# Delaying a LayerNorm's normalisation and projections by one token tile in an eight-core layer kernel

## The chip, the cores and the metric

The kernel runs on 8 cores of one Trainium2 chip. Each core computes a quarter of one of two sequences; the cores don't exchange data. The metric is the time of the slowest core in device microseconds.

## What is computed

The layer adds an attention-like branch and a feed-forward branch to its input. The change lies in the first branch, from `residual = h` to the projections; each of its steps is on every token.

```python
def _L0_attn_ref(hidden_states, in_proj_w, conv_w, conv_b, ln_g, ln_b, fc_w, fc_b, cproj_w, cproj_b, out_w):
    p = hidden_states @ in_proj_w.T              # H 1024 -> 2*I, I 2048
    h, gate = (p[..., :I], p[..., I:])
    gate = jax.nn.silu(gate)
    ...
    h = jnp.transpose(conv, (0, 2, 1)) * gate
    residual = h
    hn = _layernorm(h, ln_g, ln_b)
    m = jax.nn.silu(hn @ fc_w.T + fc_b) @ cproj_w.T + cproj_b
    h = m + residual
    return h @ out_w.T
...
xn = _layernorm(x, axis=-1)
x = x + _L0_attn_ref(xn, ...) + _L0_ffn_ref(xn, ...)
```

## The kernel before

A core holds 2048 tokens. Channels lie on the 128 partitions, tokens on the free axis, in bf16. The stages follow each other: LayerNorm of the input, the feed-forward branch (L419, L488, L542; over 2500 us), the input projection, the grouped convolution, the gate, and then the part that the change touches, for four tiles of `NT` = 512 tokens (`n_nt` = 4); last the output projection (L991) with the sum of the branches.

Each engine's program is written out by hand: a block such as `@block.vector` appends instructions to that engine's stream, and the order of the Python code is the order in each stream. Engines wait for each other through named marks on one counter each (`mark`, `wait`). A PSUM bank is written again only after the mark that `bank_done` stored for it, which `bank_wait` waits for. `IC` is 16 channel chunks of the 2048 inner channels, `HC` is 8 chunks of the 1024 outer ones.

For a tile `nt` the loop at L833 emits:

- **Statistics.** VectorE squares each of 16 chunks (L847) into a ring of two slots. TensorE sums the chunk (L860) and its square (L864) over the partitions with a column of ones, into banks `sb` and `qb`: 0 and 1 for even tiles, 2 and 3 for odd ones. VectorE turns the sums into mean and variance (L883 to L888), ScalarE into the reciprocal root (L898, L900), VectorE into the product `mr` (L907).
- **Broadcast.** TensorE spreads the two rows over the 128 partitions with fp32 matmuls (L918, L920) into `ps_tok[p]`, with `p` = `nt % 2`, and marks `bc_nt`.
- **Normalisation.** For each of 16 chunks VectorE multiplies (L935) and adds (L938), into a ring of two slots, and ScalarE scales and shifts into `rc_t` (L951, mark `hna`). Each of these L951 has a table load ahead of it in ScalarE's stream.
- **Projections**, `emit_fccp(nt - 1)`, for the tile before: the fc projection is 8 blocks of 16 matmuls (L786), each emptied by ScalarE with SiLU (L796); then cproj, 16 blocks of 8 matmuls (L814), each emptied by VectorE (L825). The blocks use banks 0 to 3 in turn, so the fifth fc block (m=4) waits for the first L796. fc waits for `hna` of its tile's last chunk alone.

Behind the loop, at L959, the projections of the last tile follow. The next tile's row arithmetic waits for `bc` of the tile before, since both use the same three rows.

The weights come as fp32 from memory and are cast to bf16 on the way, by DMAs that POOL issues in one fixed order (L609): for each tile 8 fc panels and 16 cproj panels. fc has a ring of two panels and cproj one of two; POOL waits until the matmuls of the panel before in the same slot are done. SP loads the input and stores the output.

Of the kernel before, what the change touches and what calls it, by code (L numbers as in the profile page):

```python
# [10 lines left out]
AF = mybir.ActivationFunctionType  # L11
ALU = mybir.AluOpType
# [9 lines left out]
IC = I // 128  # L22
# [28 lines left out]
def build_program(TOK=2048):  # L51
# [6 lines left out]
    NT = min(512, T)  # L58
    nt_ffn = T // NT
    n_xtiles = TOKH // 128  # L60
    n_nt = TOK // NT
# [55 lines left out]
    f_v = 1536  # L117
# [35 lines left out]
    def hg_t(k, c0, n):  # L153
        return ab[:, RB + k * TOK + c0: RB + k * TOK + c0 + n]

    def rc_t(k, c0, n):
        return ab[:, RB2 + k * TOK + c0: RB2 + k * TOK + c0 + n]
# [36 lines left out]
    def mark(name, ctr, val=None):  # L194
        mk[name] = (ctr, ctr.n if val is None else val)

    def wait(eng, name):
        ctr, val = mk[name]
        _wait_ge(eng, ctr.h, val)
# [192 lines left out]
    def bank_done(bank, name):  # L392
        bank_mk[bank] = name
# [5 lines left out]
    for it in range(NI):  # L399
        c0 = HALO + it * T  # L400

        for m in range(FC):
# [3 lines left out]
            @block.tensor  # L406
            def _(tensor, m=m, it=it, c0=c0):
                w_wait(tensor, f"w12_{it}_{m}")
                for half in range(2):
                    pan = ring(r_w12, m % 2, 2048)[:, half * 1024:(half + 1) * 1024]  # L410
                    pan3 = pan.rearrange("p (kc m) -> p kc m", kc=HC)
                    for t2 in range(nt_ffn):
                        if m == 0:
                            need = (c0 + t2 * NT + NT - 1) // 128
                            wait(tensor, f"evac{need}")
                        bank = 2 * half + t2
                        bank_wait(tensor, bank)
                        for k in range(HC):
                            ins = tensor.matmul(  # L419
                                ps_mm[bank][:, 0:NT], pan3[:, k, :],  # L420
                                xn(k, c0 + t2 * NT, NT),
                                start=(k == 0), stop=(k == HC - 1))
                    mark(f"w{half + 1}_{it}_{m}", s_t, s_t.inc(ins))
                mark(f"w12_{it}_{m}", s_t, s_t.n)
# [349 lines left out]
    def emit_fccp(nt):  # L774
# [55 lines left out]
                bank_done(bank, f"at2e_{nt}_{m}")  # L830
        mark(f"at2nt_{nt}", s_v, s_v.n)

    for nt in range(n_nt):  # L833
        sb, qb = 2 * (nt % 2), 2 * (nt % 2) + 1
        p = nt % 2

        for kc in range(IC):
            @block.vector
            def _(vector, nt=nt, kc=kc):
                if nt == 0:  # L840
                    wait(vector, f"hg_{kc}")
                li = nt * IC + kc
                if li >= 2:
                    pnt, pkc = divmod(li - 2, IC)
                    wait(vector, f"sqc_{pnt}_{pkc}")
                vector.drain()
                ins = vector.tensor_tensor(ring(r_sq, kc % 2, 512)[:, 0:NT],  # L847
                                           hg_t(kc, nt * NT, NT),
                                           hg_t(kc, nt * NT, NT), ALU.mult)
                mark(f"sq_{nt}_{kc}", s_v, s_v.inc(ins))  # L850

            @block.tensor
            def _(tensor, nt=nt, kc=kc, sb=sb, qb=qb):
                if kc == 0:
                    if nt == 0:
                        w_wait(tensor, "ones")
                    bank_wait(tensor, sb)
                    bank_wait(tensor, qb)
                wait(tensor, f"hg_{kc}")
                tensor.matmul(ps_mm[sb][0:1, 0:NT], onesb[:, :],  # L860
                              hg_t(kc, nt * NT, NT),
                              start=(kc == 0), stop=(kc == IC - 1))
                wait(tensor, f"sq_{nt}_{kc}")
                ins = tensor.matmul(ps_mm[qb][0:1, 0:NT], onesb[:, :],  # L864
                                    ring(r_sq, kc % 2, 512)[:, 0:NT],
                                    start=(kc == 0), stop=(kc == IC - 1))
                mark(f"sqc_{nt}_{kc}", s_t, s_t.inc(ins))
                if kc == IC - 1:
                    mark(f"st2_{nt}", s_t, s_t.n)

        mean = af[0:1, f_rows + 0: f_rows + NT]
        rr = af[0:1, f_rows + 512: f_rows + 512 + NT]
        mr = af[0:1, f_rows + 1024: f_rows + 1024 + NT]

        @block.vector
        def _(vector, nt=nt, sb=sb, qb=qb, mean=mean, rr=rr, mr=mr):
            wait(vector, f"st2_{nt}")
            if nt == 0:
                saq_wait_all(vector, LAST_SPILL)
            if nt >= 1:  # L880
                wait(vector, f"bc_{nt - 1}")
            vector.drain()
            vector.tensor_scalar(mean, ps_mm[sb][0:1, 0:NT], inv_n, 0.0,  # L883
                                 ALU.mult, ALU.add)
            vector.drain()
            vector.tensor_tensor(mr, mean, mean, ALU.mult)
            vector.drain()
            ins = vector.scalar_tensor_tensor(rr, ps_mm[qb][0:1, 0:NT], inv_n,  # L888
                                              mr, ALU.mult, ALU.subtract)
            mark(f"var_{nt}", s_v, s_v.inc(ins))  # L890
            mark(f"stat_sb_{nt}", s_v, s_v.n)
            bank_done(sb, f"stat_sb_{nt}")

        @block.scalar
        def _(scalar, nt=nt, rr=rr):
            wait(scalar, f"var_{nt}")
            scalar.drain()
            scalar.activation(rr, rr, AF.Ln, bias=EPS, scale=1.0)  # L898
            scalar.drain()
            ins = scalar.activation(rr, rr, AF.Exp, bias=0.0, scale=-0.5)  # L900
            mark(f"r_{nt}", s_a, s_a.inc(ins))

        @block.vector
        def _(vector, nt=nt, qb=qb, mean=mean, rr=rr, mr=mr):
            wait(vector, f"r_{nt}")
            vector.drain()
            ins = vector.tensor_tensor(mr, mean, rr, ALU.mult)  # L907
            mark(f"rows_{nt}", s_v, s_v.inc(ins))
            bank_done(qb, f"rows_{nt}")

        @block.tensor
        def _(tensor, nt=nt, p=p, rr=rr, mr=mr):
            if nt == 0:
                sload_wait(tensor, "pm")
            wait(tensor, f"rows_{nt}")
            bank_wait(tensor, 4 + 2 * p)
            bank_wait(tensor, 5 + 2 * p)
            tensor.matmul(ps_tok[p][:, 0:NT], pm[:, 0:128], rr,  # L918
                          start=True, stop=True)
            ins = tensor.matmul(ps_tok[p][:, 512:512 + NT], pm[:, 128:256], mr,  # L920
                                start=True, stop=True)
            mark(f"bc_{nt}", s_t, s_t.inc(ins))

        for kc in range(IC):
            @block.vector
            def _(vector, nt=nt, kc=kc, p=p):
                if kc == 0:
                    wait(vector, f"bc_{nt}")
                vs = af[:, f_v + (kc % 2) * 512: f_v + (kc % 2) * 512 + NT]
                li = nt * IC + kc  # L930
                if li >= 2:
                    pnt, pkc = divmod(li - 2, IC)
                    wait(vector, f"hna_{pnt}_{pkc}")
                vector.drain()
                vector.tensor_tensor(vs, hg_t(kc, nt * NT, NT),  # L935
                                     ps_tok[p][:, 0:NT], ALU.mult)
                vector.drain()
                ins = vector.tensor_tensor(vs, vs, ps_tok[p][:, 512:512 + NT],  # L938
                                           ALU.add)
                v = s_v.inc(ins)  # L940
                mark(f"vs_{nt}_{kc}", s_v, v)
                if kc == IC - 1:
                    mark(f"tokbk_{nt}", s_v, v)
                    bank_done(4 + 2 * p, f"tokbk_{nt}")
                    bank_done(5 + 2 * p, f"tokbk_{nt}")

            @block.scalar
            def _(scalar, nt=nt, kc=kc):
                wait(scalar, f"vs_{nt}_{kc}")
                vs = af[:, f_v + (kc % 2) * 512: f_v + (kc % 2) * 512 + NT]  # L950
                ins = scalar.activation(rc_t(kc, nt * NT, NT), vs, AF.Identity,  # L951
                                        bias=params[:, P_LNB + kc:P_LNB + kc + 1],
                                        scale=params[:, P_LNG + kc:P_LNG + kc + 1])
                mark(f"hna_{nt}_{kc}", s_a, s_a.inc(ins))

        if nt >= 1:
            emit_fccp(nt - 1)

    emit_fccp(n_nt - 1)  # L959

    if trunc == "H":
# [148 lines left out]
```

How the kernel before makes its waits and increments, by code:

```python
    def _wait_ge(eng, sem, val):  # L187
        key = (eng.engine, id(sem))
        if _waited.get(key, -1) >= val:
            return
        _waited[key] = val
        eng.wait_ge(sem, val)
# [4 lines left out]
    def wait(eng, name):  # L197
        ctr, val = mk[name]
        _wait_ge(eng, ctr.h, val)
# [8 lines left out]
    def w_wait(eng, key):  # L208
        idx = w_index[key]
        _wait_ge(eng, s_wq[idx % NWQ].h, 16 * (idx // NWQ + 1))
# [74 lines left out]
    def sload_wait(eng, key):  # L285
        idx = s_qidx[key]
        _wait_ge(eng, s_sq[idx % NSQ].h, 16 * (idx // NSQ + 1))
# [13 lines left out]
    def saq_wait(eng, key):  # L301
        idx = s_qidx[key]
        _wait_ge(eng, s_sq[idx % NSQ].h, 16 * (idx // NSQ + 1))
# [1 line left out]
    def saq_wait_all(eng, key):  # L305
        idx = s_qidx[key]
        for r in range(NSQ):
            cnt = (idx - r) // NSQ + 1 if idx >= r else 0
            if cnt > 0:
                _wait_ge(eng, s_sq[r].h, 16 * cnt)
# [273 lines left out]
        @block.gpsimd  # L584
        def _(gpsimd):
            lastblk = {}
            for idx, (key, dst, src, st_el, en_el) in enumerate(wplan):
                r = idx % NWQ
                if idx >= NWQ:
                    gpsimd.wait_ge(s_wq[r].h, 16 * (idx // NWQ))
                if key.startswith("acc_") or key.startswith("xr_"):
                    pre, tc2, half2 = key.split("_")
                    tc2, half2 = int(tc2), int(half2)
# [21 lines left out]
        @block.sync  # L615
# [2 lines left out]
                r = idx % NSQ  # L618
                if idx >= NSQ:
                    sync.wait_ge(s_sq[r].h, 16 * (idx // NSQ))
                if kind == "store":
```

## Time and profile before

| | us |
|---|---|
| median of 2 runs | 3831.8 |
| lowest and highest | 3828.92 and 3834.68 |
| the profiled execution | 3841.92 |
| its span, core 7, the slowest | 3840.2 |
| spans of the 8 cores | 3820.0 to 3840.2 |
| granted TensorE clock, mean | 0.949 to 0.953 of full speed |

The profile is of core 7. Times in its rows are counted from the start of that core's span. A row of the timeline gives an instruction's start and duration, and in brackets how long its engine was idle before it and which engine and tile ended the wait.

### The profile page before, as it was taken

To read this page: it belongs to the slowest core of one execution; us is meant where nothing else is said; L and a number is where in the kernel's file an instruction comes from. 1 tells how busy PE (TensorE), PEld (TensorE's weight loads), DVE (VectorE), ACT (ScalarE), POOL (GpSimd) and SP (SyncE) were. 2 spreads that over 40 slices of the span, in tenths; PEclk is the share of its full clock that TensorE was granted. 3 is DMA by queue.
4 is the path that set the end of the run, shared out by engine and by line. 5 is a ranking of instruction groups with operands and counts; after the bars stand their busy time and mean duration, and the time that the engine had idled before them with its cause. 6 is when DMAs were issued, how large, how long until landed. Compare 5 with 4: busy or idle time off the path is not lost.

```text
span 3840.2 us, 37904 instructions; the slowest of 8 cores (3820.0 to 3840.2 us)
## 1 busy us (share of the span) xinstructions
PE 3272.3 (85%) x14744; PEld 1434.1 (37%) x14744; DVE 548.4 (14%) x996; ACT 888.7 (23%) x1007; POOL 382.4 (10%) x727
## 2 busy tenths in 40 slices
PE   2778999999999988899999999998999746566654
PEld 1333444444444433344444444443444212222221
DVE  3222000000000121100000000002232342231112
ACT  2222111111111003321111111110206771451000
POOL 0000000000000210000000000012000000001222
PEclk9889999999999999999999999999999868889877
DMA  3333444444444453344444444445322123435566
GB/s 87 66 61 61 71 77 77 77 77 77 77 77 76 66 109 63 66 72 77 77 77 77 76 74 77 76 69 92 56 39 39 28 36 57 67 55 88 87 145 157
DMA packets 112144, 284.41 MB, mean 74 GB/s; under 512 B 13281, under 2 KB 37986, under 8 KB 111970
## 3 DMA queue, kind: packets, MB, share of 16 engines
q0 software_dynamic: 100016, 256.19, 40.7%
q1 hardware_dynamic: 11954, 25.80, 2.0%
q8 instruction: 120, 1.97, 0.2%
q14 instruction: 54, 0.44, 0.0%
HBM read 504.54 MB, written 16.78 MB: 136 GB/s over the span
## 4 chain that ended last, share of the span: by engine, by line
PE 80%; DMA 7%; ACT 4%; issue 3%; DVE 3%; DVEq 1%; POOL 0%; ACTq 0%; POOLq 0%; SPq 0%
PE ps_mm L488 46%; PE ps_mm L419 12%; DMA ab<-cprojT 3%; PE ps_mm L656 3%; PE ps_mm L700 3%; PE ps_mm L733 3%; PE ps_mm L542 3%; PE ps_tok L542 3%; PE ps_mm L814 2%; ACT L951 2%; PE ps_mm L786 2%; DMA af<-x 1%; PE ps_mm L991 1%; PE ps_tok L991 1%; DVE ab L448 1%
## 5 line engine op out<-in xcount | busy, mean ns | idle before, releaser
L488 PE MATMUL ps_mm<-ab 128*128 128x512 bf16 x8192 | 1773.3, 379 | 8.0 <-DVE ab L448 4.2
L488 PEld LDWEIGHTS ps_mm<-ab 128*128 128x128 bf16 x8192 | 801.4, 98 | 979.9 <-issue 19.6
L419 PE MATMUL ps_mm<-ab 128*128 128x512 bf16 x2048 | 465.4, 386 | 62.9 <-DVE ab L448 61.9
L502 ACT ACT_TABLE_LOAD x128 | 164.2, 1283 | 810.2 <-PE ps_mm L488 810.2
L527 DVE TENSOR_TENSOR ab<-ab 128x512 bf16<-128x512 bf16 x128 | 54.4, 425 | 1947.5 <-DMA ab<-w3R 1892.8
L502 ACT ACTIVATE ab<-ps_mm,params_s 128x512 bf16<-128x512 f32 x256 | 175.9, 687 | 634.0 <-PE ps_mm L488 632.4
L419 PEld LDWEIGHTS ps_mm<-ab 128*128 128x128 bf16 x2048 | 199.6, 99 | 325.6 <-issue 106.0
L814 PE MATMUL ps_mm<-ab 128*128 128x512 bf16 x512 | 137.4, 423 | 99.6 <-DMA ab<-cprojT 82.4
L786 PE MATMUL ps_mm<-ab 128*128 128x512 bf16 x512 | 140.9, 444 | 79.3 <-ACT ab L796 53.2
L434 ACT ACT_TABLE_LOAD x64 | 82.1, 1283 | 499.0 <-PE ps_mm L419 499.0
L448 DVE SCALAR_TENSOR_TENSOR ab<-ps_mm,params_s,ab 128x512 bf16<-128x512 f32 x128 | 96.1, 751 | 428.6 <-PE ps_mm L419 422.7
L542 PE MATMUL ps_mm<-ab 128*128 128x512 bf16 x512 | 133.0, 383 | 24.7 <-DVE ab L527 22.5
L609 POOL DMA_DIRECT2D ab<-h1T x128 | 67.6, 529 | 823.8 <-PE ps_mm L488 823.8
L609 POOL DMA_DIRECT2D ab<-h2T x128 | 67.6, 528 | 820.3 <-PE ps_mm L488 809.2
L991 PE MATMUL ps_mm<-ab 128*128 128x512 bf16 x256 | 69.2, 394 | 82.7 <-DMA ab<-outwR 82.3
L542 PE MATMUL ps_tok<-ab 128*128 128x512 bf16 x512 | 132.8, 382 | 0.0
L814 PEld LDWEIGHTS ps_mm<-ab 128*128 128x128 bf16 x512 | 51.0, 106 | 185.9 <-issue 147.8
L733 PE MATMUL ps_mm<-ab 128*128 128x512 bf16 x512 | 117.1, 378 | 2.1 <-DVE ab L759 0.9
L786 PEld LDWEIGHTS ps_mm<-ab 128*128 128x128 bf16 x512 | 55.8, 111 | 167.4 <-issue 126.9
L656 PE MATMUL ps_mm<-ab 128*128 128x512 bf16 x512 | 113.1, 378 | 1.1 <-DVE af L565 1.1
L360 PE MATMUL ps_tr<-identb,ab 128*128 128x128 bf16 x136 | 17.2, 306 | 112.2 <-DVE ab L344 112.2
L700 PE MATMUL ps_mm<-ab 128*128 128x512 bf16 x512 | 110.9, 379 | 0.0
(73 smaller groups left out, 1589.2 us busy)
## 6 DMA issues: line engine op xcount, KB each, us to landing
ab<-h1T POOLq DMA_DIRECT2D x128, 512.0 KB, 5.4
ab<-h2T POOLq DMA_DIRECT2D x128, 512.0 KB, 5.3
ab<-w12T POOLq DMA_DIRECT2D x64, 512.0 KB, 6.0
ab<-w3R POOLq DMA_DIRECT2D x128, 128.0 KB, 3.1
ab<-fcT POOLq DMA_DIRECT2D x32, 512.0 KB, 5.6
ab<-cprojT POOLq DMA_DIRECT2D x64, 256.0 KB, 4.3
af<-x SPq DMA_DIRECT2D x17, 512.0 KB, 3.6
scr<-af SPq DMA_DIRECT2D x32, 256.0 KB, 2.6
```

The source lines that it names most:

```text
L419: ins = tensor.matmul(ps_mm[bank][:, 0:NT], pan3[:, k, :], xn(k, c0 + t2 * NT, NT), start=(k == 0), stop=(k == HC - 1))
L448: ins = vector.scalar_tensor_tensor(hh_t(m, t2 * NT, NT), ps_mm[2 + t2][:, 0:NT], params[:, P_W2S + m:P_W2S + m + 1], ring(r_sil, t2, 512) ...
L488: ins = tensor.matmul(ps_mm[bank][:, 0:NT], pan3[:, kk, :], src_t(k, t2 * NT, NT), start=(k == 0), stop=(k == FC - 1))
L502: ins = scalar.activation(dst_t(m, t2 * NT, NT), ps_mm[bank][:, 0:NT], AF.Gelu, bias=0.0, scale=params[:, psc + m:psc + m + 1])
L542: ins = tensor.matmul(ps8[tc], hh_t(kc, tc * 128, 128), pan, start=(kc == 0), stop=(kc == FC - 1))
L609: ins = gpsimd.dma_start(out=dst, in_=src)
L656: ins = tensor.matmul(ps8[ti][:, 0:nn], pan3[:, k, :], xn(k, 124 + off, nn), start=(k == 0), stop=(k == HC - 1))
L700: ins = tensor.matmul(ps_mm[bank][:, 0:NT], pan4[:, icl, k, :], h_t(g2c + icl, nt * NT + 1 + k, NT), start=first, stop=(icl == 1 and k == ...
L733: ins = tensor.matmul(ps_mm[bank][:, 0:NT], pan3[:, k, :], xn(k, HALO + nt * NT, NT), start=(k == 0), stop=(k == HC - 1))
L786: ins = tensor.matmul(ps_mm[bank][:, 0:NT], pan3[:, k, :], rc_t(k, nt * NT, NT), start=(k == 0), stop=(k == IC - 1))
L814: ins = tensor.matmul(ps_mm[bank][:, 0:NT], pan3[:, k, :], u_t(k, nt * NT, NT), start=(k == 0), stop=(k == HC - 1))
L991: ins = tensor.matmul(ps8[j], rc_t(kc, tc * 128, 128), pan, start=(kc == 0), stop=(kc == IC - 1))
```

## The change

The normalisation moves out of the loop's body into a function `emit_apply(nt)`, unchanged. The loop emits the statistics and the broadcast of tile `nt`, then the normalisation of tile `nt - 1`, then the projections of tile `nt - 2`. What is left follows the loop: the normalisation of the last tile and the projections of the last two, in the order A3, F2, F3. Waits, buffers, banks and DMA queues are as they were; only the order in the streams of TensorE, VectorE and ScalarE differs. In the diff the loop's body appears as removed and added because of its new place; its lines are the same.

```diff
-    for nt in range(n_nt):
-        sb, qb = 2 * (nt % 2), 2 * (nt % 2) + 1
+    def emit_apply(nt):
         p = nt % 2
...
         for kc in range(IC):
             @block.vector
             def _(vector, nt=nt, kc=kc, p=p):
...
                 mark(f"hna_{nt}_{kc}", s_a, s_a.inc(ins))
 
+    for nt in range(n_nt):
+        sb, qb = 2 * (nt % 2), 2 * (nt % 2) + 1
+        p = nt % 2
+
...
         if nt >= 1:
-            emit_fccp(nt - 1)
-
+            emit_apply(nt - 1)
+        if nt >= 2:
+            emit_fccp(nt - 2)
+
+    emit_apply(n_nt - 1)
+    if n_nt >= 2:
+        emit_fccp(n_nt - 2)
     emit_fccp(n_nt - 1)
```

## Rows read from the trace of the kernel before

**Rows 1.** Page, part 5: line, engine, out<-in, count | busy, mean ns | idle before, releaser

```profile
L786 PE MATMUL ps_mm<-ab 128*128 128x512 bf16 x512 | 140.9, 444 | 79.3 <-ACT ab L796 53.2
```

**Rows 2.** Timeline, TensorE, 3056 to 3152 us: start, us, engine line op [idle before]

```profile
3056.24 2.04 PE L918 MATMUL ps_tok<-af,pm_s 1*128 1x512 f32 x2 [6.34 <-DVE af L907]
...
3059.92 0.58 PE L860 MATMUL ps_mm<-ab,onesb 128*1 128x512 bf16 x1
3093.69 0.59 PE L864 MATMUL ps_mm<-ab,onesb 128*1 128x512 bf16 x1 [33.19 <-DVE ab L847]
...
3094.49 0.63 PE L864 MATMUL ps_mm<-ab,onesb 128*1 128x512 bf16 x1
...
3095.35 0.63 PE L864 MATMUL ps_mm<-ab,onesb 128*1 128x512 bf16 x1
...
3103.92 0.38 PE L864 MATMUL ps_mm<-ab,onesb 128*1 128x512 bf16 x1
3110.36 2.04 PE L918 MATMUL ps_tok<-af,pm_s 1*128 1x512 f32 x2 [6.06 <-DVE af L907]
...
3114.04 9.96 PE L786 MATMUL ps_mm<-ab 128*128 128x512 bf16 x32
...
3151.94 9.77 PE L786 MATMUL ps_mm<-ab 128*128 128x512 bf16 x32 [16.96 <-ACT ab L796]
```

**Rows 3.** Timeline, VectorE, 3055 to 3115 us

```profile
3055.42 0.68 DVE L907 TENSOR_TENSOR af<-af 1x512 f32<-1x512 f32 x1 [2.89 <-ACT af L900]
3060.14 0.69 DVE L935 TENSOR_TENSOR af<-ab,ps_tok 128x512 f32<-128x512 bf16 x1 [4.04 <-PE ps_tok L920]
...
3109.53 0.68 DVE L907 TENSOR_TENSOR af<-af 1x512 f32<-1x512 f32 x1 [2.89 <-ACT af L900]
3114.26 0.69 DVE L935 TENSOR_TENSOR af<-ab,ps_tok 128x512 f32<-128x512 bf16 x1 [4.04 <-PE ps_tok L920]
```

**Rows 4.** Timeline, ScalarE, 3115 to 3150 us

```profile
3115.78 1.28 ACT L951 ACT_TABLE_LOAD   x1 [6.41 <-DVE af L938]
...
3149.81 1.28 ACT L796 ACT_TABLE_LOAD   x1
```

**Rows 5.** Timeline, TensorE, 3291 to 3533 us

```profile
3291.44 9.99 PE L786 MATMUL ps_mm<-ab 128*128 128x512 bf16 x32 [17.21 <-ACT ab L796]
...
3366.09 5.08 PE L814 MATMUL ps_mm<-ab 128*128 128x512 bf16 x16 [4.40 <-DMA ab<-cprojT]
...
3372.72 0.38 PE L864 MATMUL ps_mm<-ab,onesb 128*1 128x512 bf16 x1
...
3387.36 2.04 PE L918 MATMUL ps_tok<-af,pm_s 1*128 1x512 f32 x2 [6.07 <-DVE af L907]
...
3391.04 9.70 PE L786 MATMUL ps_mm<-ab 128*128 128x512 bf16 x32
...
3428.94 9.51 PE L786 MATMUL ps_mm<-ab 128*128 128x512 bf16 x32 [16.78 <-ACT ab L796]
...
3510.43 7.07 PE L786 MATMUL ps_mm<-ab 128*128 128x512 bf16 x32 [0.43 <-DMA ab<-fcT]
...
3532.95 8.72 PE L786 MATMUL ps_mm<-ab 128*128 128x512 bf16 x32 [4.87 <-DMA ab<-fcT]
```

**Rows 6.** Timeline, VectorE, 3510 us

```profile
3510.16 0.75 DVE L825 SCALAR_TENSOR_TENSOR ab<-ps_mm,params_s,ab 128x512 bf16<-128x512 f32 x1 [2.13 <-PE ps_mm L814]
```

**Rows 7.** Waits of TensorE, 3391 to 3450, then 3510.3 to 3552 us: total, times, longest

```profile
PE ps_mm L786 <- ACT ab L796: 16.8, 1, 16.8
PE ps_mm L786 <- DMA ab<-fcT: 5.2, 2, 2.9
...
PE ps_mm L786 <- DMA ab<-fcT: 11.7, 4, 4.9
```

**Rows 8.** Timeline, POOL, 3397 us

```profile
3397.83 0.54 POOL L609 DMA_DIRECT2D ab<-fcT  x1 [33.71 <-PE ps_mm L786]
```

**Rows 9.** Windows: stretch, busy of each engine, PEclk, DMA share, GB/s

```profile
3376.00:3391.00 15.00, 8.93 (x24) 2.25 (x23) 6.51 (x13) 2.54 (x3) 0.00 (x0) 0.84 0.00 0
```

More of the change, by code:

```diff
@@ L831, in emit_fccp, with _ @@
         mark(f"at2nt_{nt}", s_v, s_v.n)
+    def emit_apply(nt):
+        p = nt % 2
+        for kc in range(IC):
+            @block.vector
+            def _(vector, nt=nt, kc=kc, p=p):
+                if kc == 0:
+                    wait(vector, f"bc_{nt}")
+                vs = af[:, f_v + (kc % 2) * 512: f_v + (kc % 2) * 512 + NT]
+                li = nt * IC + kc
+                if li >= 2:
+                    pnt, pkc = divmod(li - 2, IC)
+                    wait(vector, f"hna_{pnt}_{pkc}")
+                vector.drain()
+                vector.tensor_tensor(vs, hg_t(kc, nt * NT, NT),
+                                     ps_tok[p][:, 0:NT], ALU.mult)
+                vector.drain()
+                ins = vector.tensor_tensor(vs, vs, ps_tok[p][:, 512:512 + NT],
+                                           ALU.add)
+                v = s_v.inc(ins)
+                mark(f"vs_{nt}_{kc}", s_v, v)
+                if kc == IC - 1:
+                    mark(f"tokbk_{nt}", s_v, v)
+                    bank_done(4 + 2 * p, f"tokbk_{nt}")
+                    bank_done(5 + 2 * p, f"tokbk_{nt}")
+            @block.scalar
+            def _(scalar, nt=nt, kc=kc):
+                wait(scalar, f"vs_{nt}_{kc}")
+                vs = af[:, f_v + (kc % 2) * 512: f_v + (kc % 2) * 512 + NT]
+                ins = scalar.activation(rc_t(kc, nt * NT, NT), vs, AF.Identity,
+                                        bias=params[:, P_LNB + kc:P_LNB + kc + 1],
+                                        scale=params[:, P_LNG + kc:P_LNG + kc + 1])
+                mark(f"hna_{nt}_{kc}", s_a, s_a.inc(ins))
     for nt in range(n_nt):
@@ L922, in _ @@
             mark(f"bc_{nt}", s_t, s_t.inc(ins))
[L924 to L954, printed above, removed]
-        if nt >= 1:
-            emit_fccp(nt - 1)
+        if nt >= 1:
+            emit_apply(nt - 1)
[4 more added lines that the diff above has]
+        emit_fccp(n_nt - 2)
     emit_fccp(n_nt - 1)
```

## The prediction

> **What bounds the kernel now.** I read the page first. Among its costliest groups L786, the fc projection, stands out by what sits ahead of it: 79.3 us of idle time ahead of 140.9 us of work, and 53.2 of these wait for ScalarE [rows 1]. All that the change touches lies in this part, between about 3040 and 3610 us of a span of 3840.2 us, so I read the timeline engine by engine there. I call the column statistics of token tile n S_n (16 squares on VectorE, 32 one-row matmuls, the row arithmetic), its broadcast matmuls B_n, its normalisation A_n (VectorE L935 and L938, ScalarE L951), and its two projections F_n.
>
> On TensorE the order before is S0 B0 S1 B1 F0 S2 B2 F1 S3 B3 F2 F3. The rows to look at are the idle times. Between S1's first sum matmul and its first square matmul TensorE stands still for 33.19 us [rows 2], because the squares of tile 1 are queued on VectorE behind A0 [rows 3]. In F0 it stands 16.96 us ahead of the fifth fc block (m=4) [rows 2]: that block needs a PSUM bank which ScalarE empties only after all 16 L951 of A1; ScalarE runs from 3115.78 to 3149.81 without a break [rows 4]. That is 34.03 us for 16, or 2.13 us each: a table load of 1.28 us and the operation behind it. So A_n is bound by ScalarE, and VectorE waits in it. The same stall is 17.21 us in F1 [rows 5] and 16.8 us in F2, while F3, which has no A beside it, has none [rows 7]. Between F1's last cproj and F2 lie S3 and B3 with the row arithmetic: 19.87 us (3371.17, the end of the last L814, to 3391.04) [rows 5].
>
> **The change, part by part.** Nothing is computed more or less: the same instructions and DMAs, in another order. TensorE's becomes S0 B0 S1 B1 S2 B2 F0 S3 B3 F1 F2 F3. VectorE's becomes S0 S1 A0 S2 A1 F0 S3 A2 F1 A3 F2 F3, and ScalarE's likewise. POOL's and SP's queues keep their order; the loads of the fc and cproj panels stay tied to the matmuls that free their slots. Four terms follow.
>
> First, the start of F0. B0 begins at 3056.24 as before, and S1's first sum matmul can follow at 3059.92 [rows 2]. Its squares no longer stand behind A0: VectorE is free from 3056.10, the end of L907 [rows 3], so the first square matmul comes 0.43 us after the sum matmul, at 3060.35 (0.43 us is the pitch at the lower clock: L864 at 3094.49, next L864 at 3095.35, two matmuls apart [rows 2]). From S1's first square matmul to B1 takes 3110.36 - 3093.69 = 16.67 us [rows 2], so B1 starts at 3077.02. A0 waits for B0 alone, which is long done, and starts as soon as VectorE has finished the row product. That product ends 0.15 us before B1 and the engine's next operation comes 0.08 us later (3109.53 + 0.68 = 3110.21 [rows 3], B1 at 3110.36 [rows 2]), so A0 starts at 3076.95. From A0's first operation to the next tile's first square matmul takes 3093.69 - 3060.14 = 33.55 us [rows 2, 3]: 3110.50 for S2. It follows a long idle stretch as S1 does now, so I give it S1's 16.67 us: B2 at 3127.17. F0 follows 3.68 us later (3110.36 to 3114.04 [rows 2]), at 3130.85. It began at 3114.04. Term 1: **+16.8 us**. S2 is now ahead of F0, and A0 stays exposed, since the only work behind S2 on TensorE waits for S2 too.
>
> Second, the lead in F0. Before, A1 waited for B1 and started at 3114.26, and block m=4 started 37.68 us later, at 3151.94 [rows 2, 3]. Counted from the end of the row product (3110.21) that was 41.73 us. After, A1 waits for B1 while the work just ahead of it on VectorE is S2's row product, so it starts 0.08 us after that product, beside B2: 37.76 us. Term 2: **-4.0 us** at m=4. What is late next is the panel for blocks 6 and 7, which is issued by the blocks before and moves along with them.
>
> Third, the same in F1, since A2 now needs B2 and follows S3: **-4.0 us**. S3 takes the place of S2 between F0 and F1, with the same work, at nothing.
>
> Fourth, between F1 and F2 S3 and B3 are gone. Then A3 starts when VectorE has done F1's last L825. At the present boundary of F2 and F3 that operation starts at 3510.16 and takes 0.75 us [rows 6], while TensorE's last cproj block ends at 3510.43 - 0.43 = 3510.00 [rows 5]. With the 0.08 us to the next operation A3 starts 0.99 us after that end, and m=4 of F2 another 37.68 us later: 38.67 us. Before it came 3428.94 - 3371.17 = 57.77 us after F1's end [rows 5]. Term 4: **-19.1 us**. Inside it lies the head of F2 (fc blocks 0 to 3). If it is fed as F3's is, it ends 18.1 us after F1 (3532.95 less its wait of 4.87, from 3510.00 [rows 5]), long before the 38.67 us, so A3's time hides the waits for these panels. With that cover gone F3's two waits at that place, 0.43 and 4.87 us [rows 5], would show.
>
> Sum: 16.8 - 4.0 - 4.0 - 19.1 = **-10.3 us**. Three broadcasts, with the wait about them, leave the path; A0 stays on it.
>
> Bounds. The unknown piece is S1 right behind B0. S3, at the higher clock, takes 3387.36 - 3372.72 = 14.64 us for what takes S1 16.67 [rows 2, 5], 2.0 us less; S1 wholly at the lower clock would have 15 pitches of 0.86 us, 12.9 us, where S1 has 3103.92 - 3093.69 = 10.23 [rows 2]: 2.7 us more. I take 16.67, between the two, as the sum matmul right behind B0 still shows 0.58 us, and S1's last shows 0.38 [rows 2]. S2 is bounded the same way. So the sum lies between -14.3 and -4.9 us by the clock alone.
> Beside this stands a rule of the Trainium skill, the page "TensorE: Matmul & The Clock Gate", section "HAM oscillation": after an idle gap the array restarts at half clock, each time. It speaks against counting S1 as the continuation of S0; by the trace the 6.34 us ahead of B0 do act so. By the rule the sum stays -10.3; without it it would be -12.3.
>
> The profiled execution took 3841.92 us with a span of 3840.2; the median of the runs is 3831.8, or 10.1 us less. The change is in a part that all cores run alike, so I take the difference from the median: 3831.8 - 10.3 = 3821.5.
>
> **Rivals.**
> (a) The panels' supply takes the gap back, and it ends slower. During S3, B3 and the head of F2 the POOL queue stands 33.71 us ahead of F2's third fc panel, for want of a free slot [rows 8]; if the whole of F0 to F3 were paced by loading, the gap that is taken out would come back as waits for panels. Price: up to 19.1 us, so -10.3 + 19.1 = +8.8, 3841; it decides once over 10.3 us come back. For it: F3, without a gap ahead, has 11.7 us of panel waits in fc, F2 has 5.2 [rows 7]. Against it: DMA moved 0 GB/s in 3376 to 3391 [rows 9], so supply is not what paces the part, and A3 covers the first waits. Even if all of F3's waits came to F2 on top of the stall, 6.5 us would come back, a mild form that I call (b): -3.8, 3828.
> (c) The lower clock. Both S1 and S2 at the lower clock throughout and the leads worth only half: -10.3 + 5.4 + 4.0 = -0.9, 3831. In favour: even in S3 and B3, entered from busy work, the mean granted clock is 0.84 [rows 9]; against: S1 itself starts from 33 us of idling and still averages 10.23 / 15 = 0.68 us a pitch, so most of it runs at the higher level.
> (d) The new order hides A0 as well: -10.3 - 33.6 = -43.9, 3788. Only if S2 could run beside A0; but its squares stand behind A0 on VectorE, as S1's do now.
> (e) The gain is lost in what differs from run to run: the two runs shown lie 5.8 us apart, and the time stays at 3832.
>
> **How the numbers follow.** The forecast, -14 to -5 us, has 0.6; (a) 0.07; (b) 0.12; (c) and (e) together 0.14; (d) 0.02; a larger gain than -14 by a warmer clock in F, some -20, 0.05. The predicted time is 3822. From 3808 to 3836 it holds all of the forecast, (b), (c), (e) and the warmer case, and leaves out (a), (d) and a shift of the whole chip's time between measurements; the forecast's own range is 3817 to 3827. A measurement of this kernel can tell about 2%, 77 us, from no change, and every case lies within it: 0.98 for the same, 0.01 on each side.
>
> **What the profile after would show.** S1's square matmuls right behind B0 with no 33 us wait, and that wait (some 29 to 33 us) ahead of S2's first square matmul instead; F0 starting about 74.6 us after B0 where it is 57.8 now (3056.24 to 3114.04); the ScalarE stall ahead of m=4 at about 13 us in F0 and F1; F2's first fc block under 1 us behind F1's last cproj, and its stall at 19 to 21 us with no S3 ahead. From F0's start to F3's should be 27 us less than the 396.4 us of now (3114.04 to 3510.43). I am wrong if F1's end to F2's block m=4 takes much over 39 us, if S1 or S2 takes over 20 us, or if A1 begins only after B2.

## The result and the profile after

| | before | after |
|---|---|---|
| the profiled execution, us | 3841.92 | 3824.74 |
| its span, us | 3840.2 | 3822.6 (core 2) |
| spans of the 8 cores, us | 3820.0 to 3840.2 | 3804.7 to 3822.6 |
| ratio to before | 1 | 0.9973, 95% interval 0.9961 to 0.9984 |

The ratio is taken over runs in which both kernels took turns, without those in which the cores of one half of the chip, or of both, showed a lower granted clock; the medians over all of these runs, those included, are 3840.18 us before and 3833.78 after, and over the 17 undisturbed ones of the changed kernel it is 3829.66. Here and below a ratio is turned into us with 3840: 0.9973 is -10.4 us (-15.0 to -6.1). The forecast was -10.3.

On the page of each kernel's slowest core fc (L786) loses idle time: it stood at 79.3 us, 53.2 of it for ScalarE [rows 1]. The idle time of cproj (L814) stays. Before:

```profile
L814 PE MATMUL ps_mm<-ab 128*128 128x512 bf16 x512 | 137.4, 423 | 99.6 <-DMA ab<-cprojT 82.4
```

After:

```profile
L814 PE MATMUL ps_mm<-ab 128*128 128x512 bf16 x512 | 133.2, 410 | 99.2 <-DMA ab<-cprojT 85.8
...
L786 PE MATMUL ps_mm<-ab 128*128 128x512 bf16 x512 | 134.9, 428 | 73.7 <-ACT ab L796 46.0
```

The timeline of TensorE in the changed kernel, on its slowest core, from B0 to the start of F3. The changed file numbers its lines anew: L881 makes the squares on VectorE (L847 before), L894 and L898 sum the chunks and their squares (L860, L864), L952 is the broadcast (L918), L934 ScalarE's last step of the row arithmetic (L900), L941 the row product (L907), L846 and L849 are VectorE's part of A (L935, L938), L862 is ScalarE's (L951). L786, L796 and L814 are as before.

```profile
3056.17 2.04 PE L952 MATMUL ps_tok<-af,pm_s 1*128 1x512 f32 x2 [6.34 <-DVE af L941]
...
3059.85 0.58 PE L894 MATMUL ps_mm<-ab,onesb 128*1 128x512 bf16 x1
3060.23 0.63 PE L898 MATMUL ps_mm<-ab,onesb 128*1 128x512 bf16 x1
...
3070.39 0.38 PE L898 MATMUL ps_mm<-ab,onesb 128*1 128x512 bf16 x1
3076.83 2.04 PE L952 MATMUL ps_tok<-af,pm_s 1*128 1x512 f32 x2 [6.06 <-DVE af L941]
...
3080.50 0.59 PE L894 MATMUL ps_mm<-ab,onesb 128*1 128x512 bf16 x1
3110.32 0.58 PE L898 MATMUL ps_mm<-ab,onesb 128*1 128x512 bf16 x1 [29.24 <-DVE ab L881]
...
3127.21 2.04 PE L952 MATMUL ps_tok<-af,pm_s 1*128 1x512 f32 x2 [6.06 <-DVE af L941]
...
3130.89 9.49 PE L786 MATMUL ps_mm<-ab 128*128 128x512 bf16 x32
3143.80 9.85 PE L786 MATMUL ps_mm<-ab 128*128 128x512 bf16 x32 [3.42 <-DMA ab<-fcT]
3164.84 9.57 PE L786 MATMUL ps_mm<-ab 128*128 128x512 bf16 x32 [11.20 <-ACT ab L796]
...
3263.68 2.04 PE L952 MATMUL ps_tok<-af,pm_s 1*128 1x512 f32 x2 [6.07 <-DVE af L941]
...
3267.36 9.52 PE L786 MATMUL ps_mm<-ab 128*128 128x512 bf16 x32
...
3301.31 9.60 PE L786 MATMUL ps_mm<-ab 128*128 128x512 bf16 x32 [13.42 <-ACT ab L796]
...
3375.32 4.99 PE L814 MATMUL ps_mm<-ab 128*128 128x512 bf16 x16 [4.32 <-DMA ab<-cprojT]
3380.15 7.07 PE L786 MATMUL ps_mm<-ab 128*128 128x512 bf16 x32
...
3418.99 8.79 PE L786 MATMUL ps_mm<-ab 128*128 128x512 bf16 x32 [21.41 <-ACT ab L796]
...
3495.40 8.15 PE L786 MATMUL ps_mm<-ab 128*128 128x512 bf16 x32
```

Answering to [rows 2]: the 33.19 us ahead of S1's first square are gone, and 29.24 us stand ahead of S2's first square instead. S1 takes 3070.39 - 3060.23 = 10.16 us between its first and last square, where it took 10.23. F0 begins 74.72 us after B0 (57.80 before). In F0 block m=4 starts 3164.84 - 3130.89 = 33.95 us after the first block, 37.90 before. Answering to [rows 5]: F1 shows the same 33.95 us, and F1's end (3375.32 + 4.99 = 3380.31) to block m=4 of F2 is 38.68 us, where it was 57.77.

VectorE at the two places where A now starts ahead of the next tile's broadcast:

```profile
3076.00 0.68 DVE L941 TENSOR_TENSOR af<-af 1x512 f32<-1x512 f32 x1 [2.89 <-ACT af L934]
3076.77 0.69 DVE L846 TENSOR_TENSOR af<-ab,ps_tok 128x512 f32<-128x512 bf16 x1
...
3126.39 0.68 DVE L941 TENSOR_TENSOR af<-af 1x512 f32<-1x512 f32 x1 [2.89 <-ACT af L934]
3127.16 0.69 DVE L846 TENSOR_TENSOR af<-ab,ps_tok 128x512 f32<-128x512 bf16 x1
```

A0 starts at 3076.77, 0.09 us behind the row product and 0.06 us ahead of B1 (3076.83); A1 stands the same way to B2. In [rows 3] it started 3.9 us after the broadcast had begun.

TensorE's waits in F2's fc blocks (3381 to 3440 us), with the total, the times and the longest; these answer to [rows 7]:

```profile
PE ps_mm L786 <- ACT ab L796: 21.4, 1, 21.4
PE ps_mm L786 <- DMA ab<-fcT: 5.7, 3, 2.6
```

The wait for ScalarE grew from 16.8 to 21.4 us. Block m=4 comes 3418.99 - 3380.15 = 38.84 us after F2's first block, where it came 37.90 before (3391.04 to 3428.94 [rows 5]): A3 now starts behind F1's last L825 and not beside F2's first matmuls. The four blocks ahead of it end sooner, after 17.4 us where it was 21.1; the granted clock was 1.00 of full speed in 3380 to 3398 us, and 0.79 in 3391 to 3412 us before. A3's time covers that. The panel waits stay near what they were, 5.7 against 5.2 us.

These are single cores. The same marks read from the traces of all 8 cores, as means in us:

| stretch | before | after | change | forecast |
|---|---|---|---|---|
| B0 to F0 | 57.6 | 75.0 | +17.4 | +16.8 |
| F0 to its m=4 | 37.8 | 33.9 | -3.9 | -4.0 |
| F0's end to F1 | 20.6 | 19.9 | -0.7 | 0 |
| F1 to its m=4 | 37.9 | 34.0 | -3.9 | -4.0 |
| F1's end to m=4 of F2 | 57.8 | 38.7 | -19.1 | -19.1 |
| B0 to F3's end, all of it | 541.7 | 532.6 | -9.1 | -10.3 |

What lies between the marks gave back about 1 us together. It is above all the blocks from m=4 on with their panel waits: in F0 they took 79.0 us on average, where it was 76.5, and in F2 75.1, where it was 77.0. These vary from core to core, and with them the whole stretch: it lies between 536.3 and 555.4 us before and between 530.1 and 535.5 after. A difference of two such means is good to some us, while the distances up to a block m=4 repeat within about 1 us.

### The profile page after: what moved, and what is told of

It is laid out like the page before. It is cut to its first block, busy times and chain, and to the rows that moved or that the text cites. A ratio compares the mean times of both kernels' runs of the same rounds, so it can differ in the third digit from the quotient of the medians.

```text
span 3822.6 us, 37904 instructions; the slowest of 8 cores (3804.7 to 3822.6 us)
## 1 busy us (share of the span) xinstructions
PE 3261.8 (85%) x14744; PEld 1430.6 (37%) x14744; DVE 548.5 (14%) x996; ACT 888.5 (23%) x1007; POOL 382.4 (10%) x727
## 4 chain that ended last, share of the span: by engine, by line
PE 80%; DMA 7%; ACT 4%; issue 3%; DVE 3%; DVEq 1%; POOL 0%; ACTq 0%; POOLq 0%; SPq 0%
PE ps_mm L488 46%; PE ps_mm L419 12%; DMA ab<-cprojT 3%; PE ps_mm L656 3%; PE ps_mm L700 3%; PE ps_mm L733 3%; PE ps_mm L542 3%; PE ps_tok L542 3%; PE ps_mm L814 2%; ACT L862 2%; DMA af<-x 2%; PE ps_mm L786 2%; PE ps_mm L998 1%; PE ps_tok L998 1%; DVE ab L448 1%
## 5 line engine op out<-in xcount | busy, mean ns | idle before, releaser
L814 PE MATMUL ps_mm<-ab 128*128 128x512 bf16 x512 | 133.2, 410 | 99.2 <-DMA ab<-cprojT 85.8
L786 PE MATMUL ps_mm<-ab 128*128 128x512 bf16 x512 | 134.9, 428 | 73.7 <-ACT ab L796 46.0
L542 PE MATMUL ps_mm<-ab 128*128 128x512 bf16 x512 | 133.9, 385 | 25.5 <-DVE ab L527 23.4
L814 PEld LDWEIGHTS ps_mm<-ab 128*128 128x128 bf16 x512 | 49.2, 103 | 182.8 <-issue 142.7
L786 PEld LDWEIGHTS ps_mm<-ab 128*128 128x128 bf16 x512 | 53.8, 108 | 157.1 <-issue 113.4
```

The lines of the kernel that those rows point to most:

```text
L542: ins = tensor.matmul(ps8[tc], hh_t(kc, tc * 128, 128), pan, start=(kc == 0), stop=(kc == FC - 1))
L786: ins = tensor.matmul(ps_mm[bank][:, 0:NT], pan3[:, k, :], rc_t(k, nt * NT, NT), start=(k == 0), stop=(k == IC - 1))
L814: ins = tensor.matmul(ps_mm[bank][:, 0:NT], pan3[:, k, :], u_t(k, nt * NT, NT), start=(k == 0), stop=(k == HC - 1))
```

## The experiments

Every run was taken beside the kernel before on the same chip; half, after_noa3, before_onetab and filled were taken on another chip than the others, so their times are compared by ratios, while the traces are compared across chips. After each ratio stands the mean over the cores of B0 to F3's end ("the stretch"), read from the trace: 541.7 us before, 532.6 after. It leaves out what varies elsewhere.

**after_b3 and before_b3: every broadcast three times.** The edit is the same in both kernels.

```diff
-            tensor.matmul(ps_tok[p][:, 0:NT], pm[:, 0:128], rr, ...)
-            ins = tensor.matmul(ps_tok[p][:, 512:512 + NT], pm[:, 128:256], mr, ...)
+            for rep in range(3):
+                tensor.matmul(ps_tok[p][:, 0:NT], pm[:, 0:128], rr, ...)
+                ins = tensor.matmul(ps_tok[p][:, 512:512 + NT], pm[:, 128:256], mr, ...)
```

> The changed kernel with every broadcast B_n issued three times into the same banks (same values, so the result is unchanged); each extra pair of matmuls costs 3.68 us on TensorE. Theory (B1 to B3 are off the path, A_n starts beside B_(n+1)): only B0 still delays anything (S1), +7.4 us against the changed kernel, about -3 against the kernel before. B0 to F0 grows by 7.4 plus 7.4 for B2, but block m=4 of F0 and F1 keeps its distance of 37.8 us to the end of the row product ahead of it, with a ScalarE stall of 13 less 7.4, some 6 us. Rival (the gain came from elsewhere and all four broadcasts are still on the path): +29.4 us, about +19 against the kernel before.

> The kernel before with every broadcast issued three times, result unchanged. Theory: all four are on the path (A_n and F_(n-1) both wait behind B_n), so 4 x 7.36 = +29.4 us, and the distance between this kernel and the changed one with the same edit grows from 10 to 32 us. Rival (broadcasts hide in other waits in both kernels): under +10 us.

Measured against the kernel before: 0.9983 (0.9956 to 1.0011) or -6.5 us in the changed order, 1.0077 (1.005 to 1.0103) or +29.6 us in the old one. The stretches are 536.7 (+4.1 against the changed kernel) and 571.9 us (+30.2). Three broadcasts, B2 or B1, then F0's first block and its block m=4, in the changed order:

```profile
3137.31 2.04 PE L953 MATMUL ps_tok<-af,pm_s 1*128 1x512 f32 x2 [6.06 <-DVE af L941]
...
3140.85 1.91 PE L953 MATMUL ps_tok<-af,pm_s 1*128 1x512 f32 x2
...
3144.27 1.91 PE L953 MATMUL ps_tok<-af,pm_s 1*128 1x512 f32 x2
...
3147.82 9.67 PE L786 MATMUL ps_mm<-ab 128*128 128x512 bf16 x32
...
3174.94 9.75 PE L786 MATMUL ps_mm<-ab 128*128 128x512 bf16 x32 [6.43 <-ACT ab L796]
```

and in the old one (the extra pairs left out):

```profile
3118.57 2.04 PE L919 MATMUL ps_tok<-af,pm_s 1*128 1x512 f32 x2 [6.06 <-DVE af L907]
...
3129.07 9.96 PE L786 MATMUL ps_mm<-ab 128*128 128x512 bf16 x32
...
3166.97 3.57 PE L786 MATMUL ps_mm<-ab 128*128 128x512 bf16 x8 [16.96 <-ACT ab L796]
```

The extra pairs start 3.54 and 3.42 us after the ones before, and from B2's start to F0's first block it is 10.51 us where it was 3.68: 6.8 us more for a broadcast, where I had counted 7.4. In the changed order the stall at m=4 shrinks to 6.43 us and the time from B2's start to m=4 stays 3174.94 - 3137.31 = 37.63 us, as without the extra pairs (3164.84 - 3127.21 = 37.63). In the old one the stall is the same 16.96 us and the time from B1 to m=4 grows to 48.40 from 41.58. The distances up to the blocks m=4 add up to +6.7 us on average in the changed order, which is one broadcast, and to +27.3 in the old one, which is four; the rest of +4.1 and +30.2 is what varies behind m=4. So B1 to B3 are on the path before and off it after, as the theory has it; the rivals, +29 us in the changed order and under +10 in the old one, are out.

**after_nolead: the new order, without the lead.**

```diff
                 if kc == 0:
-                    wait(vector, f"bc_{nt}")
+                    wait(vector, f"bc_{min(nt + 1, n_nt - 1)}")
```

> The changed order, but A_n waits for B_(n+1) (A3 for B3), so that A_n no longer starts beside the broadcast. Theory: three leads of 3.95 us are lost (A0, and block m=4 of F0 and F1), +11.9 us against the changed kernel, +1.6 against the kernel before: the whole gain is these broadcasts. Block m=4 of F0 and F1 comes 41.7 us after the row product again, with stalls near 17 us. Rival (the gain is the missing S3 between F1 and F2, with the clock kept up through the joined stretch): it stays near -10 us.

Measured: 1.0018 (0.9998 to 1.0037), +6.9 us against the kernel before, with -0.8 to +14.2 as its interval; the stretch is 542.5 us, 9.9 more than the changed kernel and 0.8 more than the kernel before.

```profile
3134.58 2.04 PE L952 MATMUL ps_tok<-af,pm_s 1*128 1x512 f32 x2 [6.06 <-DVE af L941]
...
3138.66 9.04 PE L786 MATMUL ps_mm<-ab 128*128 128x512 bf16 x31 [0.33 <-issue]
...
3176.16 9.26 PE L786 MATMUL ps_mm<-ab 128*128 128x512 bf16 x32 [17.44 <-ACT ab L796]
```

From B2's start to m=4 it is 41.58 us again, and the stall 17.44. By the marks it is +10.8 us against the changed kernel, 2.9 for A0 and 3.95 for each of two blocks m=4, where 11.9 were expected. The rival's -10 us lies outside the interval. The whole gain goes with the lead: joining F1 and F2 is worth nothing by itself once S2 stands ahead of F0. (Against the changed kernel the ratios give +17.3 us where 11.9 were expected, with some 8 us of uncertainty; the traces' 9.9 lies on the other side.)

**half: only S3 and B3 moved.**

```diff
-        if nt >= 1:
-            emit_apply(nt - 1)
-        if nt >= 2:
-            emit_fccp(nt - 2)
+        if nt <= 1:
+            emit_apply(nt)
+        if nt == 1:
+            emit_fccp(0)
...
-    emit_apply(n_nt - 1)
+    emit_apply(2)
+    emit_fccp(1)
+    emit_apply(3)
```

> Only S3 and B3 are moved: the order is S0 A0 S1 A1 F0 S2 S3 A2 F1 A3 F2 F3, result unchanged. Theory: S3 right behind B2 delays F1 by 0.43 + 16.6 + 3.68 = 20.7 us, A2 starts beside B3 and gives 3.95 back, and F1 to F2 saves 19.1: -2.3 us against the kernel before, so that the other 8 us of the change come from the leads of A0 and A1. Rival (joining F1 and F2 is the gain, and S3 costs little behind S2): -10 us or more. In the trace F1's end to F2's block m=4 is 38.7 us by both.

Measured: 0.9984 (0.997 to 0.9999), -6.1 us (-11.5 to -0.4); the stretch is 538.9 us, -2.8. B2, B3, F1, its m=4, and m=4 of F2:

```profile
3240.16 2.04 PE L952 MATMUL ps_tok<-af,pm_s 1*128 1x512 f32 x2 [6.36 <-DVE af L941]
...
3260.51 2.04 PE L952 MATMUL ps_tok<-af,pm_s 1*128 1x512 f32 x2 [6.07 <-DVE af L941]
...
3264.19 9.50 PE L786 MATMUL ps_mm<-ab 128*128 128x512 bf16 x32
...
3298.17 9.57 PE L786 MATMUL ps_mm<-ab 128*128 128x512 bf16 x32 [13.60 <-ACT ab L796]
...
3421.06 9.56 PE L786 MATMUL ps_mm<-ab 128*128 128x512 bf16 x32 [20.85 <-ACT ab L796]
```

S3 behind B2 costs 3264.19 - 3243.84, the time from B2's end (3240.16 + 3.68) to F1: 20.35 us, 20.7 expected. B3 to m=4 is 37.66 us, the lead is there. The interval of the time holds both theories, so the verdict rests on the trace. The marks, as means over the cores, give +20.3 from F0's end to F1, -4.0 up to m=4 of F1 and -19.1 from F1's end to m=4 of F2, together -2.8 us, where -2.3 were expected. So the move of S3 alone brings little, and the other leads come with A0 and A1.

**after_noa3: A3 left out of the changed kernel.**

```diff
-    emit_apply(n_nt - 1)
     if n_nt >= 2:
         emit_fccp(n_nt - 2)
```

F3's wait for A3 is put on A2, and so are the two of the last stage. The last 512 tokens are then not normalised, and their results are wrong.

> The changed kernel without A3: the normalisation of the last tile is left out and F3 projects what the convolution left there, so the last 512 tokens are wrong. Theory (the 38.7 us from F1's end to block m=4 of F2 are A3's): that block comes when its panel is there, as in F3 before, 22.95 us after F1's end, so -15.7 us against the changed kernel, -26 against the kernel before. Rival (panels' supply is close behind and takes most of it): -5 us or less against the changed kernel.

Measured: 0.9926 (0.9909 to 0.9944), -28.4 us against the kernel before, -18.0 against the changed one; the stretch is 513.7 us, 18.9 less than after, where 15.7 were expected. F2's first block and its m=4 on core 3:

```profile
3378.56 7.07 PE L786 MATMUL ps_mm<-ab 128*128 128x512 bf16 x32
...
3397.66 7.15 PE L786 MATMUL ps_mm<-ab 128*128 128x512 bf16 x32 [2.36 <-DMA ab<-fcT]
```

Block m=4 comes 3397.66 - 3378.56 = 19.10 us after F2's start and waits 2.36 us for its panel. I had expected 22.95 us after F1's end, from F3 on the slowest core before. The core shown is the quickest of the eight: on the others it is 19.7 to 24.3 us, and the mean is 21.8. With A3 the block came 38.7 us after F1's end. So ScalarE's A3 held it, and the supply behind it was some 17 us away on average, 14 on the slowest supplied core: rival (a) has no room in F2.

**after_onetab and before_onetab: one table load for an A_n.** ScalarE's 16 operations of a tile go into one block of its stream. The same edit in both kernels.

```diff
-            @block.scalar
-            def _(scalar, nt=nt, kc=kc):
+        @block.scalar
+        def _(scalar, nt=nt):
+            for kc in range(IC):
                 wait(scalar, f"vs_{nt}_{kc}")
...
```

> The changed kernel with the 16 ScalarE operations of each A_n in one block of its stream, so that they share one table load instead of having 16; result unchanged. Theory (A_n is bound by 1.28 + 0.81 us on ScalarE for a chunk, and A0 and the stalls at m=4 are on the path): VectorE becomes the bound of A_n with 2 x 0.77 = 1.54 us for a chunk, A_n takes 24.6 instead of 34.0 us, and 9.4 us are saved four times (A0, F0, F1, F2): -37.8 us against the changed kernel, near -48 against the kernel before; the stalls at m=4 are 3 to 4 us in F0 and F1 and 12 in F2. Rival (panels' supply paces F0 to F2, so that the stalls only move into waits for panels): only A0's 9.4 us come out.

> The kernel before with the same one-block edit of A_n's ScalarE operations as the changed kernel had (16 table loads become one), result unchanged. Theory: the edit is worth the same 37.8 us here, as A0 and three stalls at m=4 are on the path in both orders, so the two orders stay 10 us apart: -38 us against the kernel before. Rival (the shorter A_n is worth more in the changed order, where A3 stands without S3): -30 us or less here.

Measured: 0.9873 (0.9852 to 0.9894), -48.8 us, in the changed order; 0.9918 (0.9896 to 0.9939), -31.5 us (-39.9 to -23.4), in the old one. The stretches are 493.6 and 502.8 us, -39.0 against after and -38.9 against before: by them the edit is worth the same in both, and the orders stay 9.2 us apart. The interval of the old order's ratio holds the rival's -30 us as well as the theory's -38, so this rests on the traces too. ScalarE's groups in the changed order, where L866 is its part of A and L852 VectorE's (64 operations, 4 table loads):

```profile
L866 ACT ACTIVATE ab<-af,params_s 128x512 bf16<-128x512 f32 x64 | 51.6, 812 | 41.9 <-DVE af L852 41.9
...
L866 ACT ACT_TABLE_LOAD x4 | 5.1, 1283 | 68.1 <-DVE af L852 68.1
```

B2 (L956), F0 and its m=4 there:

```profile
3122.42 2.04 PE L956 MATMUL ps_tok<-af,pm_s 1*128 1x512 f32 x2 [6.06 <-DVE af L945]
...
3126.10 8.96 PE L786 MATMUL ps_mm<-ab 128*128 128x512 bf16 x32
...
3150.70 8.60 PE L786 MATMUL ps_mm<-ab 128*128 128x512 bf16 x32 [4.97 <-ACT ab L796]
```

and B1, F0 and its m=4 in the old order:

```profile
3104.03 2.04 PE L918 MATMUL ps_tok<-af,pm_s 1*128 1x512 f32 x2 [6.05 <-DVE af L907]
...
3107.71 8.97 PE L786 MATMUL ps_mm<-ab 128*128 128x512 bf16 x32
...
3136.26 8.35 PE L786 MATMUL ps_mm<-ab 128*128 128x512 bf16 x32 [9.67 <-ACT ab L796]
```

From F0's first block to m=4 it is 24.60 and 28.55 us where it was 33.95 and 37.90: 9.35 us each, 9.4 expected. A0 gave less: B0 to F0 falls by 8.0 us on average in both orders. The stalls that are left in the changed order are 5.1, 4.6 and 10.9 us on average, where I had expected 3 to 4 in F0 and F1 and 12 in F2. So 15 spare table loads in a tile made up 9.35 us of each of these distances.

**filled: a version to beat both.** Stretches that leave TensorE idle are filled with other tiles' work. In words, as the whole edit is long: S_n sums into its own token banks (`ps_tok[n % 2]`) in place of banks 0 to 3; S_(n+1) is emitted between F_n's fc blocks, B_(n+1) behind the last of them, and A_(n+1)'s chunks on VectorE between F_n's cproj blocks; A_n's ScalarE operations form one block, and so do the last two L796 of a tile. Its loop, for all tiles but the last:

```python
for nt in range(n_nt):
    ...
    for g in range(3):
        emit_fc(nt, [2 * g])
        for kc in range(6 * g, min(6 * g + 3, IC)):
            emit_stat(nt + 1, kc)
        emit_fc(nt, [2 * g + 1])
        for kc in range(6 * g + 3, min(6 * g + 6, IC)):
            emit_stat(nt + 1, kc)
    emit_rows(nt + 1)
    emit_fc(nt, [6, 7])
    emit_bc(nt + 1)
    ...
    for m in range(IC):
        while done < min(IC, (m + 1) * 16 // 13 + 1):
            emit_apply_v(nt + 1, done)
            done += 1
        emit_cp(nt, m)
    emit_apply_a(nt + 1)
```

> A version meant to beat both, result unchanged: S_(n+1) uses the token banks for its sums and is interleaved with the fc blocks of F_n, B_(n+1) follows the last fc block, and A_(n+1) is interleaved on VectorE with F_n's cproj blocks, with one table load for each A_n. Theory: only S0, B0 and A0 (24.8 us) stand ahead of F0, no stall at m=4 is left, and each F runs as F3 did, 101 us with its panel waits. From B0 to F3's end that is 3.7 + 24.8 + 4 x 101.2 = 433 us if the matmuls of S1 to S3 and B1 to B3 (10.9 us a tile) fit into the panel waits, 466 if none does, against a mean of 542 over the cores before: -76 to -108 us, a ratio of 0.972 to 0.980. Rival (the supply of panels can't hold F3's pace over four tiles without the gaps in which it runs ahead): each F takes 5 to 10 us longer and -40 to -60 us come out.

Measured: 0.9704 (0.9683 to 0.9725), -113.7 us against the kernel before, with spans of 3691.6 to 3728.8 us. The stretch is 419.3 us, -122.4. From the page, cproj (L815 here) and fc:

```profile
L815 PE MATMUL ps_mm<-ab 128*128 128x512 bf16 x512 | 127.7, 397 | 88.5 <-DMA ab<-cprojT 80.6
...
L786 PE MATMUL ps_mm<-ab 128*128 128x512 bf16 x512 | 122.8, 397 | 43.6 <-ACT ab L866 26.5
```

TensorE's waits in 3040 to 3500 us (L901 sums the squares, which L884 makes; L960 is the broadcast, L947 the row product, L866 ScalarE's part of A):

```profile
PE ps_mm L815 <- DMA ab<-cprojT: 80.6, 45, 4.7
PE ps_mm L786 <- ACT ab L866: 26.5, 1, 26.5
PE ps_mm L786 <- DMA ab<-fcT: 13.9, 9, 4.0
PE ps_tok L901 <- DVE ab L884: 6.5, 2, 6.0
PE ps_tok L960 <- DVE af L947: 6.3, 1, 6.3
```

One wait for ScalarE is left, 26.5 us for A0; the others are panels, 80.6 us for cproj and 13.9 for fc. The gain is more than the theory's upper end, -108, for I had taken F3's length from the slowest core (101.2 us). Its mean over the cores before is 97.2, and from B0 to F0 it is 30.2 here: 30.2 + 4 x 97.2 = 419.0 us, against 419.3 read. By this sum the matmuls of S1 to S3 and B1 to B3 fit into the waits, and the supply holds F3's pace over four tiles. A higher clock goes with that pace: as means over the cores the granted clock was 0.84, 0.84, 0.85 and 0.93 in F0 to F3 before, and is 0.95, 0.96, 0.97 and 0.92 here. How much of the gain is the clock's was not separated. The rival, 5 to 10 us more for each F, is out.

## Why the prediction was right, and where it was off

- **Term 1** (+16.8): measured +17.4 as a mean, and 16.9 between the two slowest cores. A0 stays exposed, as argued: 29.24 us ahead of S2's squares for the 33.19 ahead of S1's.
- **S1 behind B0 at S1's own old price**: 10.16 against 10.23 us. Of the bounds of the clock, -14.3 and -4.9, neither came near. The first matmul behind B0 took 0.58 us in both kernels, and the granted clock was 0.50 in 3056.2 to 3060.4 us before, though S0 had kept TensorE busy until 6.34 us before B0. The rule that an idle gap sends the array back to half clock (the Trainium skill, "TensorE: Matmul & The Clock Gate", section "HAM oscillation") agrees with this.
- **Terms 2 and 3** (-4.0 each): -3.9 each; after_nolead takes them away and the gain with them, and the two kernels with tripled broadcasts show which broadcasts are on the path.
- **"S3 takes the place of S2 at nothing"**: this step missed by 0.7 us. S2 took 20.6 us from F0's end to F1, and S3 in its place 19.9, as S3 took 20.0 between F1 and F2 before. On core 7 the trace splits it: VectorE once waits 0.61 us between S2's squares (3238.76), where its other waits there and in S3 are 0.16, and ScalarE's table load for L898 starts 0.40 us after L888 ends, 0.12 in S3. That is 0.45 + 0.28 us; what causes the two is open.
- **Term 4** (-19.1): -19.1, to a tenth; half, with the same edge, shows 38.7 us too, and after_noa3 shows that A3 sets it.
- **The sum**: -10.3 forecast, -10.4 measured (-15.0 to -6.1), -9.1 in the traces' stretch. That it meets the ratio so closely is luck within an interval of 9 us; the terms are what the traces bear out.
- **The absolute time**: 3822 forecast; the profiled execution took 3824.74, and the medians are 3829.66 and 3833.78, 8 to 12 us above the forecast and within the stated range. The median that I subtracted from, 3831.8, came from two runs; over more runs the kernel before has 3840.18.
- **The rivals.** (a) and (b), the panels: 0.5 us came back in F2's fc blocks, where (b) had 6.5. (c), the clock: S1 and S2 ran as S1 had. The warmer clock in F showed above all in F2, 0.88 on average for 0.85, and its blocks from m=4 on took 1.9 us less. (d), A0 hidden: it is not, and even filled still waits 26.5 us for it. (e): the interval excludes no change; it is 9 us wide, much finer than the 77 us that I took a measurement to tell.

The forecast for the profile after held in most of its numbers. On the core shown two stalls lie outside it, while the means over the cores lie near it. The stall in F0 was expected at about 13 us and was 11.20, where the blocks ahead of it ended late (3143.80 + 9.85, behind a panel wait of 3.42 us); the means are 12.8 in F0 and 14.1 in F1. The stall in F2 was expected at 19 to 21 us and was 21.41; the cores lie between 18.2 and 22.3, with a mean of 20.9. From F0's start to F3's I had forecast 27 us less than 396.4. The core shown has 3495.40 - 3130.89 = 364.51, or 31.9 less, but 396.4 was the slowest core's; the means are 386.9 and 360.2, 26.7 less.

## What to carry to other kernels

Where two in-order engines hand a tile back and forth, moving a stage back by one tile does not hide it if the work that could cover it waits behind it in the other engine's stream; count then only which links leave the path, here three broadcasts of 3.7 us with the wait about them. Before the order is changed, look at what makes the stage long: here 15 of 16 table loads were needless, worth 39 us, and the fc and cproj phases could take the next tile's statistics and normalisation, worth another 74 (493.6 to 419.3). The wait for a PSUM bank at the fifth block was here the sign that the engine that empties it was busy with another tile's work.

## What the runs showed of the hardware

- A table load of 1.28 us came ahead of every L951, each in its own block, even with the same function before it (64 times in [rows 4]'s pattern), and once for the 16 in one block, 4 times in all.
- 32 one-row matmuls a tile, spread between dense blocks that wait for panels, cost no time that the sum shows (419.3 us read, 419.0 from the lengths without them), though standing alone they take 8.2 to 10.2 us between their first and last square.
- A repeated pair of fp32 broadcast matmuls of one row took 3.42 to 3.54 us; I had counted 3.68 for it, which is the distance from a broadcast's start to the next bf16 work.
